# Layer norm ahead of the two expert stages: root on ScalarE, reciprocal on VectorE, scaling on GpSimd

**Profiler page.** The page is one execution under the profiler, slowest core; times in us unless marked ns, Lnnn a source line. Parts: engine busy times, 40 slices in busy tenths (PEclk is TensorE's granted clock), DMA queues, the critical chain, the costliest instruction groups (busy, mean ns, idle before and its releaser), DMA issues. The chain is left out here.

```text
span 3675.3 us, 72261 instructions
## 1 busy us (share of the span) xinstructions
PE 3191.6 (87%) x20682; PEld 1978.1 (54%) x20682; DVE 2633.9 (72%) x3823; ACT 1891.7 (51%) x3788; POOL 2156.6 (59%) x1311
## 2 busy tenths in 40 slices
PE   8968948888888888888888675999798975999999
PEld 4446624444454455544455464666576864555555
DVE  2457749999999999999999576444453346665665
ACT  2237756666666666666666453444343443444443
POOL 2238869999999999999999343222211122222222
PEclk9979968999999999999999885999898985999999
DMA  2224555666666656666665331011100123333332
GB/s 85 78 104 194 219 194 167 190 190 189 189 185 190 190 188 190 185 191 187 190 190 164 102 94 42 24 26 26 29 26 24 45 53 70 70 73 72 71 76 55
DMA packets 276307, 443.47 MB, mean 121 GB/s; under 512 B 124026, under 2 KB 208380, under 8 KB 268028
## 3 DMA queue, kind: packets, MB, share of 16 engines
q1 hardware_dynamic: 276220, 442.39, 40.2%
HBM read 358.46 MB, written 79.74 MB: 119 GB/s over the span
## 5 line engine op out<-in xcount | busy, mean ns | idle before, releaser
L1173 POOL TENSOR_TENSOR scan.part<-scan.state,scan.bc 128x992 f32<-128x992 f32 x512 | 1156.3, 2293 | 56.4 <-DVE scan.state L1122 29.3
L929 PE MATMUL scan.y_ps<-scan.part,keep.ident 128*128 128x496 f32 x2048 | 984.1, 620 | 67.1 <-POOL scan.part L1173 66.7
L1025 ACT ACTIVATE scan.decay_ps<-scan.ins,scan.a_neg 128x494 f32<-128x494 f32 x768 | 513.1, 673 | 451.1 <-DVE scan.state L1122 451.0
L929 PEld LDWEIGHTS scan.y_ps<-scan.part,keep.ident 128*128 128x128 f32 x2048 | 386.6, 202 | 552.7 <-issue 343.5
L1122 DVE TENSOR_TENSOR_SCAN scan.state<-scan.decay_ps,scan.drive 128x496 f32<-128x496 f32 x576 | 645.7, 1165 | 9.0 <-ACT scan.decay_ps L1025 9.0
L2608 POOL TENSOR_TENSOR moe2.accT<-moe2.accT,moe2.wy 128x256 f32<-128x256 f32 x217 | 157.6, 726 | 441.4 <-DVE moe2.wy L2575 441.4
L2532 ACT ACTIVATE moe2.hid<-moe2.hid_ps,moe2.b 128x256 f32<-128x256 f32 x496 | 208.3, 471 | 341.2 <-PE moe2.hid_ps L2481 341.2
L2564 DVE TENSOR_SCALAR moe2.hid<-moe2.hid_ps,moe2.b 128x256 f32<-128x256 f32 x496 | 217.2, 479 | 189.7 <-PE moe2.hid_ps L2481 189.7
L1100 DVE TENSOR_TENSOR scan.drive<-scan.dtu_ps,scan.bc 128x992 f32<-128x992 f32 x288 | 335.2, 1164 | 7.7 <-ACT scan.dtu_ps L1010 7.6
L974 PEld LDWEIGHTS scan.shared_ps<-scan.diag,scan.dtuT 124*128 124x128 f32 x2048 | 250.5, 193 | 80.6 <-issue 79.0
L2481 PE MATMUL moe2.hid_ps<-moe2.now,moe2.w 64*128 64x256 f32 x1984 | 283.8, 405 | 5.5 <-ACT moe2.now L2545 5.5
(11 more groups left out here) (288 smaller groups left out, 5091.2 us busy)
## 6 DMA issues: line engine op xcount, KB each, us to landing
scan.bc<-rates SPq DMA_DIRECT2D x384, 496.0 KB, 4.3
scan.ins<-spill SPq DMA_DIRECT2D x32, 1488.0 KB, 7.8
spill<-min.kept SPq DMA_DIRECT2D x32, 992.0 KB
scan.bc<-rates SPq DMA_DIRECT2D x128, 248.0 KB, 3.7
moe2.gates<-spread SPq DMA_DIRECT2D x62, 512.0 KB, 6.2
spill<-min.steps SPq DMA_DIRECT2D x32, 496.0 KB, 2.6
tok.xt<-xT SPq DMA_DIRECT2D x16, 512.0 KB, 4.4
min.x<-turned.normT SPq DMA_DIRECT2D x32, 124.0 KB, 2.1
```

The costliest lines, as they stand in the source:

```text
L929: last = pe.matmul(y_ps[:, k, 0:PAIR], ident[:, :], part[n % DEPTH][:, k, :], start=False, stop=(n == STATES - 1), skip_group_check=True)
L1025: act.activation((kept_decay if n in PE_DRIVES else decay)[k][:, :, 1:L], dt[:, :, 1:L], ACT.Exp, scale=a_neg[:, k, n:n + 1]).then_inc(dec ...
L1173: pool.tensor_tensor(part[n % DEPTH][:, :, :], state[n % DEPTH][:, :, :], over_tiles(bc[n % RING][:, 1, :], KH), ALU.mult).then_inc(parted, 1)
```

**Timings so far.**

| | before |
|---|---|
| time, median of 3 runs | 3676.91 us (3675.07 to 3682.07) |
| profiled execution: time, span | 3677.11 us, 3675.3 us |
| granted TensorE clock, mean of the execution | 0.915 |
| busy: PE, DVE, ACT, POOL | 87%, 72%, 51%, 59% |
| squares and sums of `pre1` run from, to | 2197.0 to 2249.0 us |
| centring of `pre3` runs from, to | 3010.5 to 3063.0 us |

**Reference program.**

```python
def _layernorm(x, axis=-1, eps=1e-05):
    m = jnp.mean(x, axis=axis, keepdims=True)
    v = jnp.var(x, axis=axis, keepdims=True)
    return (x - m) / jnp.sqrt(v + eps)
...
    h = _L0_tok_ref(x, ...)
    h = h + _L0_attn_ref(_layernorm(h, axis=-1), ...)
    h = h + _L0_ffn_ref(_layernorm(h, axis=-1), ...)    # gates = softmax(x @ gW + gb), top 2 of 4
    h = h + _L1_attn_ref(_layernorm(h, axis=-1), ...)
    h = h + _L1_ffn_ref(_layernorm(h, axis=-1), ...)    # gate_scores = x @ Wg + bg, top 2 of 8
    return h
```

**Modification.** In both stages the norm is split in another way over the engines. The square root of variance plus eps is taken by ScalarE in one instruction (before: VectorE added eps, GpSimd took the power). VectorE takes the reciprocal of the four columns, one period later than the power was taken before. GpSimd multiplies the centred chunk with it (before: VectorE). VectorE's centring now also waits until the scaling of the chunk four back has read its buffer. The method `dve_scale` is renamed to `scale` and is given its engine; its other callers stay on VectorE.

```diff
-    def dve_scale(self, dve, s, k, out, normed):
+    def scale(self, eng, s, k, out, normed):
         n = self.rows
-        dve.wait_ge(self.rstd_ready, k)
-        dve.tensor_tensor(out, self.cen[s][0:n], over_features(self.rstd[s][0:n, :]), ALU.mult).then_inc(normed, 1)
+        eng.wait_ge(self.rstd_ready, k)
+        eng.tensor_tensor(out, self.cen[s][0:n], over_features(self.rstd[s][0:n, :]), ALU.mult).then_inc(normed, 1)
...
-        norm = Norm(sc, "norm", P, LC, EPS, powers[:, 0, :], slots=DEEP)
+        eps_col = sc.sb("eps_col", [P, 1])
+        norm = Norm(sc, "norm", P, LC, EPS, eps_col, slots=DEEP)
...
-                sp.wait_ge(zeroed, 1)
+                sp.wait_ge(zeroed, 2)
...
-                run(act, [(0, square), (TURN, keep)])
+
+                def root(t, s):
+                    wait_reuse(act, norm.rstd_ready, t, s, slots=DEEP)
+                    norm.act_root(act, s, job_number(t, s) + 1)
+                act.wait_ge(zeroed, 2)
+                run(act, [(0, square), (1, root), (TURN, keep)])
...
                 dve.memset(w[:, :, :], 0.0).then_inc(zeroed, 1)
+                dve.memset(eps_col[:, :], EPS).then_inc(zeroed, 1)
                 dve.wait_ge(weights_in, 48)
 
                 def centre(t, s):
                     dve.wait_ge(x_in[s], t * 32 + 32)
+                    wait_reuse(dve, normed, t, s, slots=DEEP)
                     norm.dve_centre(dve, s, job_number(t, s) + 1, x[s][:, :, :])
 
                 def variance(t, s):
-                    norm.dve_variance_eps(dve, s, job_number(t, s) + 1)
-
-                def scale(t, s):
-                    wait_reuse(dve, turned, t, s, slots=DEEP)
-                    norm.dve_scale(dve, s, job_number(t, s) + 1, xn[s][:, :, :], normed)
+                    norm.dve_variance(dve, s, job_number(t, s) + 1)
+
+                def rstd(t, s):
+                    wait_reuse(dve, normed, t, s, slots=DEEP)
+                    norm.dve_rstd(dve, s, job_number(t, s) + 1)
...
-                run(dve, [(0, centre), (1, variance), (2, scale), (TURN + 2, keep_scores)])
+                run(dve, [(0, centre), (1, variance), (2, rstd), (TURN + 2, keep_scores)])
 
             @block.gpsimd
             def _(pool):
-                def rstd(t, s):
-                    norm.pool_rstd(pool, s, job_number(t, s) + 1)
-                run(pool, [(1, rstd)])
+                def scale(t, s):
+                    wait_reuse(pool, turned, t, s, slots=DEEP)
+                    norm.scale(pool, s, job_number(t, s) + 1, xn[s][:, :, :], normed)
+                run(pool, [(2, scale)])
```

More of the change, by code:

```diff
@@ L461, in scale @@
                     dve.wait_ge(stored[s], t * 2 * MOVED)
-                    norm.dve_scale(dve, s % 2, job(t, s) + 1, xn[s][0:HALF], normed)
+                    norm.scale(dve, s % 2, job(t, s) + 1, xn[s][0:HALF], normed)
                 run(dve, [(2, keep_energy), (3, scale), (2, coefficients), (2, centre), (2, variance)])
@@ L1386, in scale1 @@
                     norm1.dve_rstd(dve, s % 2, job(t, s) + 1)
-                    norm1.dve_scale(dve, s % 2, job(t, s) + 1, y1[s % 2][0:HALF], normed1)
+                    norm1.scale(dve, s % 2, job(t, s) + 1, y1[s % 2][0:HALF], normed1)
                 def scale2(t, s):
@@ L1391, in scale2 @@
                     norm2.dve_rstd(dve, s % 2, k)
-                    norm2.dve_scale(dve, s % 2, k, y2[s % 2][0:HALF], normed2)
+                    norm2.scale(dve, s % 2, k, y2[s % 2][0:HALF], normed2)
                     dve.wait_ge(normed2, k)
@@ L2161, in scale @@
                     wait_reuse(dve, turned, t, s)
-                    norm.dve_scale(dve, s, number(t, s) + 1, xm[s][:, :, :], normed)
+                    norm.scale(dve, s, number(t, s) + 1, xm[s][:, :, :], normed)
                 pipeline(dve, CHUNKS, SLOTS, [(3, keep_qk(dve, 0, 1)), (2, scale), (0, centre), (3, keep_qk(dve, 1, 1)),
```

**Predicted.** The prediction took VectorE to bound both changed stages, with TensorE as near the limit after the change. Saving 20 us less 2 us given back made 18 us, so 3659 us, range 3652 to 3668 us.

**Outcome.** Change in run time: -0.51%.

| | before | after |
|---|---|---|
| time, median of 6 runs each | 3678.7 us (3674.18 to 3686.52) | 3661.11 us (3654.92 to 3665.99) |
| ratio to before, 95% interval | | 0.9949 (0.9932 to 0.9966) |
| profiled execution: span | 3675.3 us | 3664.2 us |
| `pre1`: first load to start of `top1` | 2191.7 to 2254.4: 62.7 us | 2196.9 to 2250.9: 54.0 us |
| `pre3`: first load to start of `top2` | 3007.2 to 3070.1: 62.9 us | 3002.8 to 3057.8: 55.0 us |

The kernel is 0.5% faster. Between the two traces the stages are shorter by 8.7 and 7.9 us, together 16.6 us; the part between them is 0.9 us shorter, the part behind the second 1.2 us longer. The part ahead of the first stage, where no line differs, happens to be 5.2 us longer in the trace after; over the eight traces of this case, whose kernels differ only in the two stages, the first load of `pre1` comes anywhere from 2188.8 to 2196.9 us.

The account below looks back on a forecast made before the run.

Parts of the forecast that it names:

- What bounds the kernel where the change acts: In both changed stages VectorE bounds; in the first's window it is busy 51.56 of 56 us.
- What leaves VectorE and what comes: Per chunk, scaling (0.426 us) and adding eps (0.170 us) leave VectorE, a reciprocal comes: 0.36 us net, 1.30 us left.
- The period of a chunk: In both stages, 1.41 us a chunk with handovers, from 1.73 and 1.75 us; three engines at 1.24 to 1.30 us.
- no wait would close a loop: In both stages, every step a chunk goes through keeps a period or more of slack, so waits should not bind.
- 20 us: Gross saving over both stages: 30 x 0.33 + 30 x 0.34 us.
- 0.33 us for the first stage: Saving per chunk in the first stage, counted 30 times.
- What is given back: One root table load in the second stage, 1.28 us, and longer fill and drain, about 0.5 us a stage: 2 us.
- 18 us: Net saving of the whole kernel: 20 - 2 us.
- The way to a slower kernel: Two table loads of 1.28 us every chunk bring ScalarE to 3.8 us a chunk, about 3805 us; slower: chance 0.03.
- other doubt: In both stages, TensorE's transposes and gate products, with handovers, hold the period at 1.55 us: smaller gain, 3667 us.

**Why the prediction was right, and where a term was off.**

**The main cause.** The two stages ahead of the experts were bound by VectorE, busy 1.66 of the 1.73 us of a chunk, and the change takes the scaling of 0.426 us off it. With the scaling alone put back on VectorE, and root and reciprocal left where the change had put them, the kernel took 3678.91 us, the time of before (ratio to before 1.000, 95% interval 0.9989 to 1.001), against 3661.11 us for the whole change. That GpSimd's slow power was gone from the way of a chunk had no part in it: in that run GpSimd did nothing and the gain was nil. It was a condition, though: with the scaling moved and the power left on GpSimd, GpSimd had 1.01 + 0.64 us a chunk and was busy 94% of the time, and the kernel took 3679.17 us.

**What bounds the kernel where the change acts.** The prediction named VectorE; that held, as the run with the scaling put back shows.

**What leaves VectorE and what comes.** The prediction counted 0.36 us net and 1.30 us of work left. The reciprocal of four columns took 0.163 us and VectorE was busy 1.32 us a chunk. The amount held, but not all of it is work that the prediction had counted: the centring, taken to stay at 0.42 us, took 0.48 us in the mean in the first stage, because GpSimd's product got in its way. Root (0.30 us, as in another stage of the trace before) and product (0.61 us instead of the 0.73 us of a sum of the same size with two full operands) fitted into ScalarE and GpSimd.

**The period of a chunk: the step that failed.** The prediction set 1.41 us and said that three engines would stand at the limit and that no wait would close a loop. It left out SyncE, which issues the loads. Two loads a chunk start 0.66 and 0.74 us apart, and each turn of the loop of four chunks costs 0.29 us more, which is 1.47 us a chunk; before, at 1.73 us, that lay hidden, and SyncE waited 6.5 us for the centring to free buffers within the first stage. In the changed kernel it never waits for a buffer. The periods became 1.44 and 1.48 us, the second with one issue that took 1.31 us instead of 0.47 us. From the first centring to the last the stages shrank from 52.2 to 43.2 us and from 52.5 to 44.3 us; 17.2 us were saved, not 20 us. (By the prediction's own periods of 1.73 and 1.41 us, its 0.33 us for the first stage is 0.32 us, which changes its sum by 0.3 us.) Letting SyncE run eight chunks ahead of the centring left waits for loads in the middle of both stages and periods of 1.42 and 1.45 us, though in that kernel each pair of issues also cost 0.08 us more; with half as many loads besides, the periods were 1.36 and 1.39 us and VectorE waited only for the first load. So it is the number of issues, not the buffers, that held the stages.

**What is given back.** The prediction took off 2 us for a table load and for slower filling and draining. From first load to the start of what follows the stages shrank by 8.7 and 7.9 us, 16.6 us in sum, so all this cost 17.2 - 16.6 = 0.6 us. The load of the root's table took 1.28 us but delayed the first reciprocal of the second stage by 0.6 us only, as VectorE went on centring. A second load, which the prediction did not foresee, came ahead of the exponential of the last sort and was over 12.86 us before it was needed. The saving was 2.8 us too large and the loss 1.4 us too large, so the misses partly cancel. That 18 us stand so close to the 17.6 us between the medians is luck: the traces account for 16.6 us in the two stages, and the interval of the ratio leaves 12 to 25 us.

**The way to a slower kernel.** The prediction feared that ScalarE might load its function tables anew, twice for every chunk and 1.28 us each, for the root and the copies. The trace shows one load in the second stage and none in the first. The Trainium skill, "ScalarE: Activation LUTs", Table sets: the hidden batching unit, says that cheap functions such as copy are in every set; this trace agrees, with one load for 31 roots and 62 copies.

**TensorE.** The prediction's other doubt, that TensorE's transposes and gate products would hold the period at 1.55 us, was not borne out: with the same work at the same granted clock of 0.50, periods of 1.36 and 1.39 us were reached when the issuing of loads was out of the way. TensorE was then busy 96% and VectorE 97% of the time; which of the two would be next is open.

**What to carry to other kernels.**

Before work is moved off the engine that bounds a stage, set the new period against every queue, that of the engine that issues the loads too: here its 1.40 us a chunk, plus the turn of its loop, was hidden at a period of 1.73 us and became the limit at 1.44 us. An engine that is to take over work has to be emptied first; with GpSimd's power left in place the move of the scaling gained nothing (3679.17 us), and it paid once ScalarE took the root and VectorE the reciprocal. And when loads are merged to spare issues, keep a long dimension outermost: two loads joined along a dimension of size 2 moved the same bytes at 45 instead of 84 GB/s and took 91 us more than the changed kernel, while half as many loads of twice the rows took 3658.16 us, no more than it. That the small dimension is the reason was not tested by a run of its own.

**What the hardware showed that was not expected.**

The centring on VectorE, which reads two tiles from SBUF, took 424 to 427 ns before. In the changed kernel it took up to 632 ns beside GpSimd's product, which reads SBUF too. The timelines of the changed kernel show by how much (start, us):

```profile
2237.54 0.61 POOL L115 TENSOR_TENSOR pre1.xn<-pre1.norm_cen,pre1.norm_rstd 128x256 f32<-128x256 f32 x1 [0.77 <-DVE pre1.norm_rstd L110]
...
2241.77 0.61 POOL L115 TENSOR_TENSOR pre1.xn<-pre1.norm_cen,pre1.norm_rstd 128x256 f32<-128x256 f32 x1 [0.84 <-PE pre1.turn_ps L1497]
...
2237.88 0.55 DVE L75 SCALAR_TENSOR_TENSOR pre1.norm_cen<-pre1.norm_sum,pre1.x 128x256 f32<-128x256 f32 x1
...
2242.04 0.62 DVE L75 SCALAR_TENSOR_TENSOR pre1.norm_cen<-pre1.norm_sum,pre1.x 128x256 f32<-128x256 f32 x1
```

In both pairs the centring ends 0.28 us after the product does (2238.43 against 2238.15, and 2242.66 against 2242.38), though one begins 0.34 us and the other 0.27 us into the product. Every centring of the first stage that begins less than 0.5 us into a product ends 0.28 or 0.29 us after it. VectorE's sums, which read one tile, were 421 ns at most. With the scaling on GpSimd and the power left there too, the order was at times the other way round: the centring began first and kept its length, and the product took 0.84 or 0.85 us instead of 0.61 us, three times in the first stage up to 2248 us.

```profile
2220.61 0.42 DVE L75 SCALAR_TENSOR_TENSOR pre1.norm_cen<-pre1.norm_sum,pre1.x 128x256 f32<-128x256 f32 x1
...
2220.66 0.85 POOL L115 TENSOR_TENSOR pre1.xn<-pre1.norm_cen,pre1.norm_rstd 128x256 f32<-128x256 f32 x1
```

The Trainium skill, "SBUF — State Buffer", SBUF: two separate sides, says that a VectorE instruction with two SBUF inputs and a GpSimd instruction that reads SBUF exclude each other, and that the one that starts second waits for the other; these traces agree, in both orders. In the first stage of the changed kernel the centring took 484 ns in the mean against 425 ns before, so 0.06 us a chunk of what VectorE gained went back; where the loads were out of the way and the two met in nearly every chunk, the median was 553 ns.
